# Measurement by three products, two value-projection steps placed earlier, and four weight sums made by transfers

## The diff under test

Three parts.

1. The value projection of the real part goes behind the sixth unit (`EARLY = 6`). The steps ahead of it, which were done for one token after each unit, are done for two tokens after each of two units, and start earlier.
2. The measurement is made of three real products per half: k1 = (Mr + Mi) x re, Mi x (-re - im) and Mr x (im - re), with mr = k1 + the second and mi = k1 + the third. ScalarE copies k1 out, VectorE adds. The sum Mr + Mi, and those of the interaction's steps 6 and 7, which VectorE made for the steps, are made by two transfers each: a plain one, then one issued by GpSimd that adds to what is there.
3. The order changes around them: VectorE takes `terms(0, ...)` into step 5 and `add_pairs`, `add_terms` into step 6; TensorE does the pair weights of token 3 ahead of two of the products of step 6; and more of the `top_x_turned` products stand ahead of the measurement (26 before it, 2 between it and the product with `post_W`, 4 behind), where 19, 2 and 11 stood.

```diff
 G2_R = 2 * KT
 G2_I = G2_R + KT
-EARLY = 10
+EARLY = 6
 V_R = G2_I + EARLY
 QK = G2_I + KT + 1
 V_I = QK + 2
@@ -87,8 +87,8 @@
 BIAS_AFTER = G1_R + 7
 BIAS_IN = 11
 S_EVAC_AFTER = G2_I + 2
-S_T_AFTER = G2_I + 3
-S_SPLIT_AFTER = G2_I + 6
+S_T_AFTER = G2_I + 2
+S_SPLIT_AFTER = G2_I + 5
 
...
+def two_tokens(i):
+    return range(2 * i, 2 * i + 2) if 0 <= i < N // 2 else ()
...
+            m_sum_last = sb("m_sum_last", [P, HALF], F32, late)
...
                 return (sup[:, :, :].rearrange("p j c -> p (j c)"), squares[:, :, :, :].rearrange("p h j c -> p (h j c)"))[s]
             if s >= 6:
-                return (sums_mid[:, 1, :], sum_of(1))[s - 6]
+                return sum_of(s - 6)
             return sums_mid[:, s - 2, :] if s < 4 else sums_last[:, s - 4, :]
+
+        def meas_place(j, et, count=1):
+
+            if j == 2:
+                return bank(2 + et // 2)[:, et % 2 * P:(et % 2 + count) * P]
+            return bank(j)[:, et * P:(et + count) * P]
+
+        def m_sum(half):
+
+            return m_sum_last[:, :] if half else sums_mid[:, 1, :]
 
...
+            def begin_sum(s):
+                sp.wait_ge(S["products_done"], s - 5)
+                sp.dma_start(sum_of(s), w_plain[INT - TX + 2 + s][:, 0:HALF]).then_inc(sum_begun[s - 6], 16)
...
+                if u in (INT + 6, INT + 7):
+                    begin_sum(u - INT)
                 if u == MEAS + 1:
                     load_x_again()
+                    for half in range(2):
+                        sp.wait_ge(S["products_done"], N)
+                        sp.dma_start(m_sum(half), w_plain[MEAS - TX + 2][:, half * HALF:(half + 1) * HALF])\
+                          .then_inc(m_sum_begun[half], 16)
...
+            def add_to_sum(s):
+                pool.wait_ge(sum_begun[s - 6], 16)
+                pool.dma_start(sum_of(s), w_plain[INT - TX + 2 + s][:, HALF:UNIT], accum_op=ALU.add)\
+                    .then_inc(sum_added[s - 6], 16)
+
+            def add_to_m_sum(half):
+                pool.wait_ge(m_sum_begun[half], 16)
+                pool.dma_start(m_sum(half), w_plain[MEAS + 1 - TX + 2][:, half * HALF:(half + 1) * HALF], accum_op=ALU.add)\
+                    .then_inc(m_sum_added[half], 16)
+
             for s in range(2 * N):
+                if s in (3, 4):
+                    add_to_sum(s + 3)
+                if s in (6, 7):
+                    add_to_m_sum(s - 6)
                 mark_zeros(s)
...
             def phasor(s):
                 half, n = divmod(s, N)
                 at = cols_of(half)
+                if s == 2 * N - 1:
+                    turned(0)
                 act.wait_ge(S["ri_ready"], s + 1)
                 act.activation(cos[:, n, at], ri[:, 0, n, at], ACT.Square)
                 act.activation(unit_y[:, n, at], ri[:, 1, n, at], ACT.Square).then_inc(S["squared"], 1)
-                if s == 2 * N - 1:
-                    turned(0, (0, 1, 2))
                 act.wait_ge(S["n2_ready"], s + 1)
                 act.activation(unit_y[:, n, at], cos[:, n, at], ACT.Abs_reciprocal_sqrt).then_inc(S["y_ready"], 1)
                 act.wait_ge(S["y_ready"], s + 1)
...
-            def turned(half, which):
-
-                for j in which:
-                    act.wait_ge(S["sup_turned"], 2 if half == 0 else 3)
-                    act.activation(sup_t[:, j, 2 * half:2 * half + 2].rearrange("p k b -> p (k b)"), sup_place(half, j > 0),
-                                   ACT.Identity, scale=-1.0 if j == 2 else 1.0)\
-                       .then_inc(S["sup_im_t" if j else "sup_re_t"], 1)
+            def turned(half):
+
+                act.wait_ge(S["sup_turned"], 3 if half else 2)
+                act.copy(sup_t[:, 0, 2 * half:2 * half + 2].rearrange("p k b -> p (k b)"), sup_place(half, 0))\
+                   .then_inc(S["sup_re_t"], 1)
...
-                if S_EVAC_AFTER <= u < S_EVAC_AFTER + N:
-                    s_copy(0, u - S_EVAC_AFTER)
-                if S_SPLIT_AFTER <= u < S_SPLIT_AFTER + N:
-                    s_words(0, u - S_SPLIT_AFTER)
+                for n in two_tokens(u - S_EVAC_AFTER):
+                    s_copy(0, n)
+                for n in two_tokens(u - S_SPLIT_AFTER):
+                    s_words(0, n)
...
-            turned(1, (0,))
+            turned(1)
             for k in range(1, 4):
                 lengths(k)
+            act.wait_ge(S["k1_done"], 1)
+            act.copy(td[:, :], bank(0)).then_inc(S["k1_copied"], 1)
             act.wait_ge(S["norm_in"], 1)
             act.activation(small[:, 6:7], small[:, 5:6], ACT.Sqrt).then_inc(S["norm_ready"], 1)
 
-            for i, squares_of in enumerate((tb, tc)):
-                act.wait_ge(S["meas_done"], i + 1)
-                act.activation(squares_of[:, :], bank(i), ACT.Square).then_inc(S["meas_sq"], 1)
+            act.wait_ge(S["mr_made"], 1)
+            act.activation(tb[:, :], tb[:, :], ACT.Square).then_inc(S["mr_squared"], 1)
+            for i in range(2):
+                act.wait_ge(S["mi_made"], i + 1)
+                act.activation(tc[:, cols_of(i)], tc[:, cols_of(i)], ACT.Square).then_inc(S["mi_squared"], 1)
                 act.wait_ge(S["amp_in"], i + 1)
-                act.activation(ta[:, cols_of(i)], squares_of[:, 0:DH], ACT.Sqrt).then_inc(S["amp_ready"], 1)
+                act.activation(ta[:, cols_of(i)], tb[:, cols_of(i)], ACT.Sqrt).then_inc(S["amp_ready"], 1)
...
                     c.step(dve.tensor_tensor(pairs, *both(cos), ALU.mult))
                 if s == SUP_AFTER:
-                    interfere(s)
-                if s == SUP_AFTER:
-                    a = c.step(dve.tensor_tensor(products, *both(sin), ALU.mult))
-                    terms(0, 0)
+                    for part in range(2):
+                        add_pairs(0, part)
                 if s is not None:
                     dve.wait_ge(S["squared"], s + 1)
                     dve.scalar_tensor_tensor(n2, n2, TINY, y, ALU.max, ALU.add).then_inc(S["n2_ready"], 1)
-                if t is not None and s != SUP_AFTER:
+                if s == SUP_AFTER - 1:
+                    terms(0, 0)
+                if t is not None:
                     a = c.step(dve.tensor_tensor(products, *both(sin), ALU.mult))
                 if t is not None:
                     dve.wait_ge(S["zero_made"], t + 1)
                     c.step(dve.tensor_tensor(pair_zero[:, first:first + k, at_t], zero[:, 0:k, at_t],
                                              zero[:, m:m + 1, at_t].broadcast_to([P, k, DH]), ALU.add))
                 if s == SUP_AFTER:
-                    terms(0, 1)
-                    for part in range(2):
-                        add_pairs(0, part)
                     for part in range(2):
                         add_terms(0, part)
-                    interfere(s + 1)
...
+                if s == SUP_AFTER - 1:
+                    terms(0, 1)
...
-            def turned_imaginary(half):
-
+            def turned_mixed(half):
+
+                re, mixed = (sup_t[:, j, 2 * half:2 * half + 2].rearrange("p k b -> p (k b)") for j in (0, 1))
+                apart = sup_t[:, 2, 2 * half:2 * half + 2].rearrange("p k b -> p (k b)")
+                dve.wait_ge(S["sup_re_t"], half + 1)
                 dve.wait_ge(S["sup_turned"], 2 * half + 2)
-                for sign in (1, 2):
-                    dst = sup_t[:, sign, 2 * half:2 * half + 2].rearrange("p k b -> p (k b)")
-                    dve.tensor_scalar(dst, sup_place(half, 1), 1.0 if sign == 1 else -1.0, None, ALU.mult)\
-                       .then_inc(S["sup_im_t"], 1)
+                dve.scalar_tensor_tensor(mixed, re, -1.0, sup_place(half, 1), ALU.mult, ALU.subtract).then_inc(S["sup_mix_t"], 1)
+                dve.tensor_tensor(apart, sup_place(half, 1), re, ALU.subtract).then_inc(S["sup_mix_t"], 1)
 
...
-                if S_SPLIT_AFTER <= u < S_SPLIT_AFTER + N:
-                    s_rest(0, u - S_SPLIT_AFTER)
+                for n in two_tokens(u - S_SPLIT_AFTER):
+                    s_rest(0, n)
...
             for s in range(2 * N):
-                if s < SUP_AFTER:
-                    interfere(s)
-                if s in (N, N + 1):
-                    sum_weights(s + 2)
+                interfere(s)
                 phasor_and_pairs(s, s - 1 if (s - 1) % N and s else None)
             phasor_and_pairs(None, 2 * N - 1)
+            turned_mixed(0)
 
             for part in range(2):
                 terms(1, part)
                 add_pairs(1, part)
                 add_terms(1, part)
-            turned_imaginary(1)
+            turned_mixed(1)
             dve.wait_ge(S["lengths"], 4)
             c.wait(c.step(dve.tensor_reduce(small[:, 4:5], small[:, 0:4], AX.X, ALU.add)))
             c.wait(c.step(dve.tensor_scalar(small[:, 5:6], small[:, 4:5], EPS_MAG, None, ALU.add)))
             dve.reciprocal(small[:, 5:6], small[:, 5:6]).then_inc(S["norm_in"], 1)
             dve.wait_ge(S["rows_loaded"], 16)
```

(85 more changed lines are left out.)

## What the kernel has to compute

```python
def enc(W1, b1, g, be, W2, b2):                  # twice: real "er", imaginary "ei"; IN = HID = 2048
    h = gelu(_ln(x @ W1.T + b1, g, be))
    return (h @ W2.T + b2).reshape(Bsz, N, D)    # N = 4 tokens, D = 512
sr, si = enc(er...), enc(ei...)
qr = heads(sr @ Wq_r.T + bq_r)  # likewise qi, kr, ki, vr, vi;  8 heads
mag = sqrt(ar ** 2 + ai ** 2 + 1e-08) * HD ** (-0.5)
w = softmax(mag)
attn_r = (w @ vr) @ Wo_r.T + bo_r                # attn_i likewise
R = attn_r @ int_Wr[n] - attn_i @ int_Wi[n]      # per token n
I = attn_r @ int_Wi[n] + attn_i @ int_Wr[n]
f = cos(atan2(Ii * Rj - Ri * Ij, Ri * Rj + Ii * Ij)) * strength
sup_r = einsum('bijd,bjd->bd', f, R); sup_i = einsum('bijd,bjd->bd', f, I)
norm = sqrt(sum(sup_r ** 2 + sup_i ** 2) + 1e-08); sup_r /= norm; sup_i /= norm
mr = sup_r @ meas_Mr.T - sup_i @ meas_Mi.T       # the measurement
mi = sup_r @ meas_Mi.T + sup_i @ meas_Mr.T
amp = sqrt(mr ** 2 + mi ** 2)
z = gelu(_ln(amp @ post_W.T + post_b, post_g, post_be))
# strength: 4 values per token and row, gathered from tables
h = concatenate([z, r_x], axis=1)
y = relu(relu(h @ W_top1 + b_top1) @ W_top2 + b_top2) @ W_top3
```

## Baseline

| | |
|---|---|
| time, median of 3 runs | 416.08 us (415.2 to 424.44) |
| profiled execution, its own time | 415.42 us |
| its span, slowest core | 413.6 us (cores 411.5 to 413.6) |
| PE busy | 390.8 us (94%) |
| DVE busy | 286.8 us (69%) |
| ACT busy | 279.4 us (68%) |
| POOL busy | 17.1 us (4%) |
| chain that ended last | PE 47%, DMA 25%, DVE 18%, ACT 7% |
| DMA | 96.16 MB, mean 232 GB/s |

### One profiled run, no edit

How to read it: one execution, slowest core, us unless ns; L and a number is a source line. 1 busy time by engine, 2 the same in 40 slices (tenths; PEclk the granted TensorE clock), 3 DMA queues, 4 the chain that set the end, 5 groups by cost and what they waited for, 6 DMA issues and landing times.

```text
span 413.6 us, 5585 instructions; the slowest of 8 cores (411.5 to 413.6 us)
## 1 busy us (share of the span) xinstructions
PE 390.8 (94%) x2168; PEld 313.2 (76%) x2168; DVE 286.8 (69%) x448; ACT 279.4 (68%) x427; POOL 17.1 (4%) x24
## 2 busy tenths in 40 slices
PE   0889999899998999998999999999999999999997
PEld 0666677687786887786888888876678888888886
DVE  2678888789898788789575524524765569989721
ACT  3558767998969998787596996799675333312224
POOL 3000000000000000000002100000000012201000
PEclk9999999999999999999999999999999999999999
DMA  8999999999999999999999632220084068704000
GB/s 205 331 342 339 345 348 345 341 319 332 336 340 344 341 343 325 348 340 342 326 330 342 228 103 103 101 103 2 2 245 189 0 219 251 294 0 154 0 2 0
DMA packets 13876, 96.16 MB, mean 232 GB/s; under 512 B 1717, under 2 KB 1734, under 8 KB 2454
## 3 DMA queue, kind: packets, MB, share of 16 engines
q1 hardware_dynamic: 13546, 95.46, 68.0%
q0 software_dynamic: 304, 0.35, 0.5%
HBM read 95.80 MB, written 0.00 MB: 232 GB/s over the span
## 4 chain that ended last, share of the span: by engine, by line
PE 47%; DMA 25%; DVE 18%; ACT 7%; issue 2%; SPq 0%; ACTq 0%; DVEq 0%
DVE w_lo L735 10%; PE high_banks L1253 9%; PE low_banks L1133 8%; PE high_banks L1080 8%; DMA raw<-w2i 7%; DMA raw<-w2r 7%; DMA raw<-w1r 6%; PE low_banks L1119 5%; ACT w_hi L440 4%; DMA raw<-w1i 4%; PE high_banks L1229 3%; PE low_banks L1229 3%; PE low_banks L1173 2%; PE low_banks L1299 2%; PE low_banks L1192 2%
## 5 line engine op out<-in xcount | busy, mean ns | idle before, releaser
L735 DVE TENSOR_TENSOR w_lo<-raw,w_hi 128x1024 fp32r<-128x1024 f32 x144 | 169.6, 1220 | 60.9 <-ACT w_hi L440 60.7
L440 ACT CAST w_hi<-raw 128x1024 fp32r<-128x1024 f32 x144 | 143.7, 1047 | 39.0 <-DMA raw<-w1r 20.1
L1080 PE MATMUL high_banks<-w_hi,hs 128*128 128x512 f32 x128 | 42.2, 398 | 1.1 <-DVE w_lo L735 1.0
L1080 PE MATMUL low_banks<-w_hi,hs 128*128 128x512 f32 x128 | 41.9, 398 | 1.1 <-DVE w_lo L735 1.0
L1080 PE MATMUL low_banks<-w_hi,x_hi 128*128 128x512 f32 x64 | 27.4, 428 | 14.7 <-DVE w_lo L735 14.5
L1133 PE MATMUL low_banks<-hs,w_hi 128*128 128x512 f32 x128 | 40.2, 395 | 0.0
L1080 PEld LDWEIGHTS high_banks<-w_hi,hs 128*128 128x128 f32 x128 | 24.0, 188 | 8.2 <-DVE w_lo L735 1.9
L1080 PEld LDWEIGHTS low_banks<-w_hi,hs 128*128 128x128 f32 x128 | 24.0, 188 | 7.8 <-issue 1.4
L1080 PEld LDWEIGHTS low_banks<-w_hi,x_hi 128*128 128x128 f32 x64 | 12.4, 193 | 21.9 <-issue 13.0
L1080 PE MATMUL high_banks<-w_hi,x_hi 128*128 128x512 f32 x64 | 26.1, 408 | 1.9 <-DVE w_lo L735 1.9
L1133 PEld LDWEIGHTS low_banks<-hs,w_hi 128*128 128x128 f32 x128 | 23.9, 188 | 5.3
(11 more groups left out here) (206 smaller groups left out, 671.4 us busy)
## 6 DMA issues: line engine op xcount, KB each, us to landing
raw<-w1r SPq DMA_DIRECT2D x16, 1024.0 KB, 15.8
raw<-w1i SPq DMA_DIRECT2D x16, 1024.0 KB, 14.5
raw<-w2r SPq DMA_DIRECT2D x16, 1024.0 KB, 14.5
raw<-w2i SPq DMA_DIRECT2D x16, 1024.0 KB, 14.8
raw<-w_plain SPq DMA_DIRECT2D x14, 1024.0 KB, 5.3
raw<-w_split SPq DMA_DIRECT2D x8, 1024.0 KB, 12.0
raw<-x SPq DMA_DIRECT2D x1, 1024.0 KB, 12.5
top_first<-w_plain SPq DMA_DIRECT2D x1, 1024.0 KB, 8.7
```

The source lines that it names most:

```text
L440: act.copy(words(h)[0], unit_raw(u)[:, half * HALF:(half + 1) * HALF]).then_inc(S["w_hi_ready"], 1)
L735: dve.tensor_tensor(lo, unit_raw(u)[:, half * HALF:(half + 1) * HALF], hi, ALU.subtract)\
L1080: mm = pe.matmul(bank(4 * e + c), x[a_][:, k, :], w[b_][:, chunk * 512:(chunk + 1) * 512], start=k + j == 0, stop=k == KT - 1 and j == 2)
```

## Expected

The prediction took weight transfers to bound the kernel up to about 196 us, then almost wholly PE. It summed 416.1 + 2 lost at the early projection - 1.5 gained at the end, shaded to 415.6 us, range 411.8 to 418.8.

## On the chip

Run time went up by 0.81%.

The changed kernel took 419.92 us (median of five runs, 418.09 to 426.0), the kernel before 416.5 us in the runs beside it. The ratio is 1.0081, 95% interval 1.0044 to 1.0119: 0.8% slower, above the range of 411.8 to 418.8 us. Runs in which the cores of one die were slower at a lower clock (two of the five of each kernel) are left out of this ratio, and of every ratio and median from here on; the median of the changed kernel without them is 419.9 us, of the kernel before 416.1 us.

What follows compares the result with a forecast made beforehand.

Steps and rivals of the forecast that it cites:

- The start of the value products: Value projection moved behind the sixth unit: PE was placed to start it at 187.5 us, where 185.4 would break even.
- the forecast's 2 us: Early value projection: about 2 us lost, as work of two tokens stands both before and behind the value weights.
- the 11.16 us of value products: Real part's value projection: its time in the profile before the change, with no term for a longer one in the sum.
- the shading: Last step of the sum: the total lowered to 415.6 us because the estimated start was held to be cautious.
- the gain at the end: Stretch at the end, interaction and measurement: net gain of 1.5 us from less DVE and PE work, after new waits.
- the earlier turn: Last turn of the superposition: comes about 2.2 us earlier, with fillers and waits for DVE reckoned in.
- forecast wait of 0.6 us for the amplitude: Ahead of PE's 3.45 us product: 0.6 us of waiting expected, as the three-product form needs more steps before the amplitude.
- the 0.3 us at the second turn: Second turn, after the amplitude: PE was expected to wait 0.3 us there.
- The strongest rival in the prediction: Interaction's sixth step: 512 KB adding transfer lands some 11 us late, about 426 us; slower by over 2% had chance 0.05.

## Looking back

### Why the prediction was wrong

**What made the kernel slower.** The main cause is the early value projection of the real part (48 products, behind the sixth unit of the imaginary encoder's second layer), with the real encoder's tokens split two at a time just before it. Put alone into the kernel before, this took 420.95 us against 416.0, ratio 1.0120 (1.0097 to 1.0143); that is 4.9 us, more than the 3.4 us that the whole change lost. In the changed kernel the layers end 3.6 us later than before on the median core (226.7 against 223.1 us), and what follows them is 1.0 us shorter. With the projection put back behind the tenth unit, the median core was level with before, 413.35 us both, and the ratio fell from 1.0081 to 1.0042. The other parts gave back 1.1 us on a core that waits for no transfer, but the transfers that make the sums filled the DMA queue, and their cost falls on the slowest core: in the kernel with the tokens split one unit earlier, leaving them out took 1.6 us off the time.

**The start of the value products was forecast well.** The prediction put the start at 187.5 us and called 185.4 the point where nothing is lost. The slowest core started at 187.42 us, the median core at 186.5. VectorE stood in the way, as forecast: two tokens 2.07 us, the value weights 2.27 us, two more tokens 2.08 us. On the median core the start moved forward by 9.1 us (195.6 to 186.5), and 4 x 2.72 = 10.9 us of layer units moved behind it, which leaves 1.8 us lost. That is the forecast's 2 us, for the reason it gave. With the splits one unit earlier and the projection still behind the sixth unit, the layers ended 3.1 us earlier than in the changed kernel and the ratio to the kernel before fell from 1.0081 to 1.0036, 1.9 us. So the tokens' work behind the value weights was the cause, not the sixth unit as such.

**The step that failed: the 11.16 us of value products were carried over as they were.** The sum of the prediction has 2 us for the later start and nothing for the products themselves. They took 12.79 us on the median core, where they had taken 11.14. The late start is a wait of PE, 3.2 us on the slowest core, and the forecast took it for time only. In the trace the granted clock fell to 0.50 (1.2 GHz) right behind that wait, and was back at 1.00 within 4 us. When 14 products of zeros were laid into the wait, the clock stayed at 1.00 and the value products took 11.17 to 11.22 us on all eight cores, with VectorE and the transfers as busy as they were. The 1.6 us are so shown to be the clock's; that kernel's time (ratio 1.0066, 1.0036 to 1.0097) doesn't show the gain by itself. By the Trainium skill, TensorE: Matmul & The Clock Gate (What's actually happening), the clock is set by how busy the array has been recently, at 1.2 or 2.4 GHz, and the number of products that run at the lower one varies from run to run of the same kernel. This case's traces agree, here from core to core: with the early projection alone the same 48 products took 12.50 us on one core and 14.09 on another. With 1.8 + 1.6 = 3.4 us up to there, the layers' end moved by 3.6 us on the median core, where the sum had 2.

**The rest of the miss.** The prediction's terms, 416.1 + 2 - 1.5, give 416.6 us. It was then shaded down to 415.6, since the estimated start was held to be cautious. The start of the median core was indeed 1.0 us earlier than estimated, but so was that core's start in the kernel before, by 0.7 us against the slowest core from which the estimate was made; nothing was gained by it. The measured 419.9 us is 4.3 us above the forecast: about 1.6 for the clock, 1.0 for the shading, 0.5 for the gain at the end, and 1.2 since the slowest core moved by 3.9 us where the median core moved by 2.7.

**The gain at the end.** Forecast 1.5 us (its terms, 2.2 for the earlier turn less waits of 0.6 and 0.3, make 1.3). The median core of the changed kernel won 1.0 us behind the layers, and a core that waits for no transfer 1.1 (188.7 to 188.8 against 189.87 us). The size was so nearly right, but not all of its terms. The forecast wait of 0.6 us for the amplitude was there on every core; the 0.3 us at the second turn was not. Two waits were not forecast. PE waits 1.6 us for the layer norm on every core where it waited 0.2, since six of the eight fillers (products of the input with the top layer's weights, which need nothing from these stages) that had covered it were moved in between the products of the measurement. And on a core that waits for no transfer, PE waits up to 1.6 us for the terms of the second half's pair weights, where it waited 0.2. In four of the experiments one to three cores fell to a lower clock behind the layer norm's wait, and the 32 records of the top layer's products took 5.47 us in place of 3.84.

**The transfers: the right suspect at the wrong place.** The strongest rival in the prediction was an adding transfer that comes too late for the sixth step of the interaction. PE waited for none there. But eight transfers of 512 KB raised the share of the DMA engines from 0.54 to 1.00 between 340 and 380 us, and the top layer's first weights, which had landed 7.7 to 10.9 us after issue, took 15.6 to 22.7 us. PE waited for them 1.0 to 2.0 us on four cores; two other cores stood still for 1.2 and 1.5 us ahead of the first product with the measurement's sum, and one of these for 0.6 us at the second top unit. Of these waits, a single one ahead of the terms of the pair weights costs little, since it takes up the 1.6 us that a core would wait for those terms: the core that waited 1.8 us for the first top unit had a rest of 188.9 us, and the one with the further wait of 0.6 us at the second unit had 189.6, the longest. The kernel with the splits one unit earlier took 417.2 us; with these transfers left out as well (and raw weights in place of the sums), no core waited for a transfer, and it took 415.6 us, ratio 0.9989 (0.9977 to 1.0000) to the kernel before. With the transfers kept and the first top unit moved ahead of them in the same full queue, the wait went to the sum, 4.65 us on the slowest core, and the kernel took 420.6 us.

**The slowest core.** The prediction reckoned with one core. Before, all cores took the same 189.84 to 189.89 us behind the layers. Waits for transfers fall on some cores and not on others, and the time goes by the maximum of eight. That is why, with the projection behind the tenth unit again, the median core was level with before and the kernel still 0.42% slower (1.0021 to 1.0063): its slowest core was 1.7 us above. What stays open is how much of that is due to the transfers and how much to the fewer fillers at the layer norm. The kernel without the transfers, with the fillers as they are, still had two cores with the 5.47 us; the fillers alone put back were not tried. The three products of the measurement were not run by themselves either, so what they give without the transfers and the new order is not shown.

### What to carry to other kernels

Before you move a stage forward, list what has to be done for it on each engine and see that none of it stands behind the load the stage waits for; here one unit's difference in that order was worth 1.9 us. Price a wait of TensorE as its length plus what the products behind it may cost at half clock (here 1.4 to 3.0 us behind waits of 3.2 to 4.1 us), and keep some independent products for each such wait: taking fillers from one wait to shorten another moves the risk. A transfer that saves a vector instruction is free only while the queue has room; look at the share of the DMA engines in just that stretch, and at the slowest core, not at the one core whose trace you read.

### What the runs showed that was not expected

- The wait ahead of the value products, 3.2 to 4.1 us, was followed by a granted clock of 0.50 on all eight cores, in the changed kernel and with the early projection alone. A wait of about 1.4 us at the same place, in the three kernels with the splits one unit earlier, was followed by none on any of their 24 cores. But at the layer norm, behind small products, a wait of 1.6 us was followed by a lower clock (0.56 and 0.59 in the 4 us that were read on one core) on 8 of the 48 cores of the six kernels that have it. The price was 1.4 to 3.0 us for the 48 products of 512 columns and 1.63 us for the 32 records of the top layer.
- A wait is named by the profile after what it saw end last. On one core of the changed kernel a wait of 2.0 us stands under a VectorE instruction that these products do not need; the first top unit was issued at 352.8 us and landed 22.7 us later, at 375.5, and PE went on at 375.56. So that wait too was for the transfer.
- In the full queue of the changed kernel, the plain transfers of 512 KB for the measurement's sum took 13.2 to 18.3 us from issue to landing and the adding ones 8.7 to 13.0 us, where the plain 512 KB of the input, at the same place in the kernel before, took 5.7 to 8.0 us. By the Trainium skill, DMA: Bandwidth & Descriptors (Anatomy of one DMA — SWDGE (gpsimd) path), a transfer issued by GpSimd takes about 2.0 us plus its bytes over 436 GB/s. By an estimate from that page, 512 KB would be 3.2 us; the measurements in the full queue are about three to four times that, and they decide here.
- Where PE came to them straight from other products, the 48 value products took 10.88 us (0.227 us each), and 11.13 us where it came from a wait of 1.4 us.
